# A bitwise threshold search in a mixture-of-experts block: two bits per step in written-out code instead of one bit per step in a loop

## The chip, the cores and the metric

The kernel runs on one core of one Trainium2 chip. The metric is the device time of one execution in microseconds (us). Each core has its own engines, which run side by side and wait for each other through semaphores: TensorE (PE in the profile) for matrix products, VectorE (DVE), ScalarE (ACT), GpSimd (POOL), and SyncE (SP), which here only issues DMAs.

## The reference

The input x is 16 x 256 = 4096 tokens of 128 features. Three residual layers follow each other: experts, attention, experts. What matters here is how an expert layer chooses its tokens:

```python
scores = jax.nn.softmax(xf @ gate_w.T, axis=-1)      # 4096 tokens x 8 experts
vals, idx = jax.lax.top_k(scores.T, k)               # k = 4096 // 8 = 512 tokens for each expert
y = layernorm(xf[idx]) ...                           # then fc1, gelu, fc2, times the score
xf = xf.at[flat_idx].add(out)                        # scattered back and added
x = x + 0.5 * xf_layer                               # the layer as a half residual
```

So for each of 8 experts the 512 tokens with the highest scores are wanted, in no particular order. The block does this twice, once in each expert layer, on different data.

## The kernel before, in words

**An expert layer.** The tokens are normalised (VectorE statistics, ScalarE and VectorE normalising), transposed on TensorE, and multiplied by the gate weights (lines 873 to 882). VectorE turns the logits into probabilities (lines 1228 to 1235); TensorE transposes them (line 890), and VectorE copies them out of PSUM into `score_t`, a tile of 128 partitions x 256 elements (line 1242). In that tile 16 partitions hold the 4096 scores of one expert, so that all 8 experts are handled at once.

**The search.** The probabilities are positive floats, whose order is that of their bit patterns read as integers. The 512th highest score of each expert is found from its highest bit down, 30 bits in all. One step, for one bit, is this:

1. VectorE compares the 256 scores of every partition with the candidate pattern `cand` and counts those that are not below it into `lane_cnt` (line 1252; the count is fetched by an instruction of its own, which the profile calls DVE_READ_ACCUMULATOR). At its end it signals TensorE.
2. TensorE multiplies the counts by a matrix of ones and zeros, `same_bf`, which adds up the 16 partitions of each expert and gives every partition its expert's count (line 896).
3. Meanwhile VectorE computes `seen`, the candidate with the next lower bit set (line 1254).
4. VectorE compares the count with 512; where it is less, the bit has to go (line 1256), and an exclusive or gives the next candidate (line 1258).

Steps 1, 2 and 4 depend on each other, and each waits for a semaphore that the one before raises. The steps are written out five at a time (`UNROLL`) in the body of a hardware loop that turns six times, on VectorE and on TensorE (`Fori`, lines 1249 and 894). At the end of each turn VectorE shifts the table `bits` down by five places (line 1259).

**After the search.** VectorE marks scores above and equal to the threshold (lines 1264 and 1265), breaks ties by running sums, and VectorE and TensorE together turn the marks into row numbers (lines 1269 to 1300, 899 to 922). GpSimd then gathers the chosen rows from the DRAM tensor `table` (line 567), TensorE and ScalarE run the two layers of each expert (lines 944 to 971, 743), VectorE scales (lines 1317, 1320), and GpSimd scatters the results by DMAs that add into `x_mid` or `out` (line 578). Within GpSimd's queue the order is written out: four experts are gathered, then a scatter and a gather alternate.

**Beside the search.** ScalarE computes the rows of `table` (line 720) and the residual's start (line 724), and SyncE stores both (lines 410 and 412). A gather needs the stored table, and a scatter the stored start.

**At the kernel's start** GpSimd builds constants (lines 506 to 537). VectorE's first instruction, in `slot_constants` (line 1194), waits for one of them; the statistics of x (line 1150) follow.

## Time and profile before

| | |
|---|---|
| time, median of 3 runs | 869.0 us (868.12, 869.00 and 871.19) |
| span of the profiled execution | 873.5 us; its own time is not listed apart from the three |
| PE busy | 606.5 us (69%) |
| DVE busy | 485.6 us (56%), 1566 instructions |
| ACT busy | 291.3 us (33%) |
| POOL busy | 232.3 us (27%) |
| expert layer 0, about | 0 to 210 us |
| attention, about | 210 to 670 us |
| expert layer 1, about | 656 to 873 us |

Busy shares are means over stages with different limits. For a change in one stage the views that count are the timeline of that stage and the chain of waits that runs through it: what an engine waits for just before each instruction, and when the things made beside it are wanted.

### The profile page before, as it was taken

What the parts mean: (1) busy time and instruction counts of PE and PEld (TensorE: products, weight loads), DVE (VectorE), ACT (ScalarE), POOL (GpSimd) and SP (SyncE); (2) the same over time, 40 slices, a digit from 0 to 9 for tenths busy, and PEclk for the clock granted to TensorE, in tenths of its full rate; (3) what the DMA queues carried; (4) which work ended last, traced back from release to release, by engine and by line L of the source; (5) the groups of instructions that cost most, each with busy time, mean ns of one, the idle gap of its engine ahead of it and who ended that gap; (6) DMA issues with size and microseconds to landing.
All of it is one profiled execution on the core that took longest, in us unless ns stands there. A gap on an engine that the chain in (4) does not pass through costs nothing.

```text
span 873.5 us, 25189 instructions
## 1 busy us (share of the span) xinstructions
PE 606.5 (69%) x10830; PEld 486.8 (56%) x10830; DVE 485.6 (56%) x1566; ACT 291.3 (33%) x487; POOL 232.3 (27%) x236
## 2 busy tenths in 40 slices
PE   3711899750674689998999889999864711899850
PEld 2700466540332578887888788888753700466540
DVE  7577422223751458586878677768779367422220
ACT  3580144350443133333333333333312580134310
POOL 5000548865344000000000000014220000558764
PEclk9999999985785669899999999999997555599985
DMA  5552123335389745556556445644462442123332
GB/s 134 179 156 60 39 27 43 45 31 109 122 222 232 144 64 99 76 95 82 97 85 101 76 96 80 113 74 103 87 139 68 154 129 70 36 29 45 44 28 21
DMA packets 104604, 79.30 MB, mean 91 GB/s; under 512 B 25753, under 2 KB 97586, under 8 KB 104370
## 3 DMA queue, kind: packets, MB, share of 16 engines
q1 hardware_dynamic: 91058, 62.78, 34.3%
q0 software_dynamic: 13440, 14.95, 11.0%
q8 instruction: 85, 1.39, 0.8%
q14 instruction: 21, 0.17, 0.1%
HBM read 50.64 MB, written 27.01 MB: 89 GB/s over the span
## 4 chain that ended last, share of the span: by engine, by line
PE 38%; DVE 25%; POOL 15%; issue 13%; DMA 6%; ACT 2%; SPq 1%; DVEq 0%; POOLq 0%; ACTq 0%
PE banks L1032 8%; DVE arena L1390 5%; PE banks L1089 5%; POOL out_dram L578 5%; POOL x_mid L578 5%; PE banks L1058 5%; PE banks L1035 4%; POOL arena L567 3%; PE banks L1099 3%; DMA key_parts<-arena 2%; PE banks L873 2%; DVE arena L1150 2%; PE banks L1050 2%; DMA x_mid<-arena 2%; PE banks L896 1%
## 5 line engine op out<-in xcount | busy, mean ns | idle before, releaser
L812 ACT ACTIVATE arena<-banks 128x1024 f32<-128x1024 f32 x96 | 98.3, 1024 | 198.5 <-PE banks L1058 198.5
L1390 DVE TRANSPOSE_TENSOR_REDUCE arena<-banks 128x32 f32<-128x1024 f32 x96 | 120.0, 1250 | 44.9 <-PE banks L1035 37.5
L1032 PE MATMUL banks<-arena 128*128 128x32 bf16 x3072 | 127.8, 194 | 15.3 <-issue 8.0
L1032 PEld LDWEIGHTS banks<-arena 128*128 128x128 bf16 x3072 | 106.9, 101 | 37.7 <-issue 33.8
L567 POOL DMA_INDIRECT arena<-table,arena x64 | 61.7, 964 | 121.2 <-DVE arena L1300 102.7
L1035 PE MATMUL banks<-arena 96*128 96x64 bf16 x1536 | 81.0, 198 | 5.0 <-issue 5.0
L627 POOL COPY arena<-arena 128x576 f32<-128x576 f32 x8 | 5.3, 667 | 290.8 <-PE banks L1089 287.3
L743 ACT ACTIVATE arena<-banks,arena 128x512 f32<-128x512 f32 x64 | 44.0, 687 | 93.4 <-PE banks L961 93.4
L1058 PE MATMUL banks<-arena 128*128 128x64 bf16 x1536 | 64.3, 197 | 3.3 <-issue 3.3
L961 PE MATMUL banks<-arena 128*128 128x512 f32 x128 | 64.2, 637 | 1.8 <-DVE arena L1332 1.8
L1035 PEld LDWEIGHTS banks<-arena 96*128 96x128 bf16 x1536 | 62.0, 101 | 5.8 <-issue 5.8
L1058 PEld LDWEIGHTS banks<-arena 128*128 128x128 bf16 x1536 | 61.4, 101 | 5.8 <-issue 4.1
L971 PE MATMUL banks<-arena 128*128 128x128 f32 x512 | 62.0, 281 | 1.6 <-ACT arena L743 1.6
L971 PEld LDWEIGHTS banks<-arena 128*128 128x128 f32 x512 | 60.6, 198 | 3.2 <-ACT arena L743 3.2
L896 PE MATMUL banks<-arena 128*128 128x1 bf16 x60 | 11.1, 186 | 66.4 <-DVE arena L1252 66.4
L1099 PE MATMUL banks<-arena 128*32 128x128 f32 x1536 | 54.0, 280 | 4.7 <-issue 4.6
L578 POOL DMA_INDIRECT out_dram<-arena x32 | 50.3, 1571 | 25.0 <-DVE arena L1320 8.7
L578 POOL DMA_INDIRECT x_mid<-arena x32 | 50.2, 1568 | 24.4 <-DVE arena L1320 8.6
L1089 PE MATMUL banks<-arena 128*9 128x128 f32 x1536 | 54.1, 282 | 3.6 <-DVE arena L1419 1.4
L1332 DVE TENSOR_SCALAR arena<-banks,arena 128x512 f32<-128x512 f32 x16 | 12.9, 809 | 68.6 <-PE banks L952 68.6
L1317 DVE TENSOR_TENSOR arena<-banks,arena 128x512 f32<-128x512 f32 x16 | 11.1, 691 | 67.4 <-PE banks L971 25.0
L896 PEld LDWEIGHTS banks<-arena 128*128 128x128 bf16 x60 | 6.2, 104 | 71.9 <-DVE arena L1252 71.9
(184 smaller groups left out, 1009.1 us busy)
## 6 DMA issues: line engine op xcount, KB each, us to landing
query_parts<-arena SPq DMA_DIRECT2D x8, 768.0 KB, 5.6
arena<-query_parts SPq DMA_DIRECT2D x16, 384.0 KB
table<-arena SPq DMA_DIRECT2D x2, 2176.0 KB, 9.4
arena<-in_L_ffn_fc2s_dram SPq DMA_DIRECT2D x4, 1024.0 KB, 10.7
arena<-query_parts SPq DMA_DIRECT2D x16, 256.0 KB
arena<-query_parts SPq DMA_DIRECT2D x32, 128.0 KB
key_parts<-arena SPq DMA_DIRECT2D x8, 384.0 KB, 6.0
arena<-query_parts SPq DMA_DIRECT2D x16, 192.0 KB
```

The source lines that it names most:

```text
L567: pool.indirect_dma_start(out=rows[:, s, :], out_offset=None, in_=table[n], in_offset=bass.IndirectOffsetOnAxis(ap=idx[:, s:s + 1], axis=0 ...
L578: pool.indirect_dma_start(out=total[n], out_offset=bass.IndirectOffsetOnAxis(ap=idx[:, s:s + 1], axis=0), in_=osb[:, e % 2, j, :], in_offs ...
L743: nc.scalar.activation(hT[:, e % 2, c, :], psum[:, H_B[k % 2], :], ACT.Gelu_apprx_tanh, bias=b1T[:, e * NC + c:e * NC + c + 1]).then_inc(s ...
L812: nc.scalar.activation(dst, psum[:, 2 * r:2 * r + 2, :].rearrange("p u (h n) -> p u h n", h=H), ACT.Exp, scale=HD ** -0.5).then_inc(s_prob, 1)
L961: pe.matmul(psum[:, H_B[k % 2], :], w1T[:, e, P * c:P * c + P], yT[:, e % 2, :], start=True, stop=True).then_inc(s_h, 1)
L971: last = pe.matmul(o, hT[:, e % 2, c, P * j:P * j + P], w2T[:, e, c, :], start=(c == 0), stop=(c == NC - 1))
L1032: pe.matmul(sc[:, :, 2 * a:2 * a + 2], rel_k[:, y:y + P], q_st[:, r, :, q0 + 2 * a:q0 + 2 * a + 2], start=(a == 0), stop=False, skip_group ...
L1035: last = pe.matmul(sc[:, 2 * g:2 * g + 2, :], k_two[0:96, r, g, L * b + P * kb:L * b + P * kb + P], q_two[0:96, r, g, :, q0:q0 + 32], star ...
L1058: last = pe.matmul(psum[:, 2 * (s % 3) + u, 64 * g:64 * g + 64], m_wts[:, s % 3, col:col + 1].to_broadcast([P, P]), eye2, start=False, sto ...
L1089: end = pe.matmul(psum[32 * j:32 * j + HD + 1, bank, P * u:P * u + P], v_pair[:, buffer, 2 * batch + kb, 4 * u + j, :], probs[:, blk, H * ...
L1099: end = pe.matmul(psum[32 * j:32 * j + 32, bank, P * u:P * u + P], rel_v[:, HD * x:HD * x + 32], probs[:, blk, :, q0:q0 + 4], start=(kb == ...
L1390: step(v.tensor_reduce(mp, psum[:, 2 * (s % 3):2 * (s % 3) + 2, :].rearrange("p u (h n) -> p (u h) n", n=32), AX.X, ALU.max, apply_transpo ...
```

## The change

The search has 15 written-out steps, each of which fixes two bits. In a step the three candidates whose two bits are 01, 10 and 11 are each counted, by three instructions like line 1252 with outputs in three tiles (`marks`) and counts in three columns of `lane_cnt`. The last one signals TensorE, whose matmul has three columns. VectorE then compares three counts with 512 (one instruction over 3 elements), folds the three answers into one pattern `flip` by an exclusive-or reduction (a new instruction), and one exclusive or over 3 elements gives the three candidates of the next step. `seen3`, over 3 elements, is computed while TensorE works, as `seen` was. The loops on both engines, the shift of `bits` and the memsets of `cand` and `bits` ahead of each search are gone. In their place the constants of all steps, `tries` and `undo`, are written once, at the head of VectorE's program, in `digit_tables`: 15 x 4 memsets of 1 or 3 elements, one memset of `fails`, and a copy of 15 elements.

```diff
-    SCORE_BITS, UNROLL = 30, 5
+    SCORE_BITS = 30
+    DIGITS = SCORE_BITS // 2
...
+        tries = place(3 * DIGITS)[0].bitcast(I32).rearrange("p (k j) -> p k j", j=3)
+        undo = place(3 * DIGITS)[0].bitcast(I32).rearrange("p (k j) -> p k j", j=3)
...
-                with pe.Fori(0, SCORE_BITS // UNROLL) as i:
-                    for u in range(UNROLL):
-                        pe.wait_ge(s_mask, i * UNROLL + (n * SCORE_BITS + u + 1))
-                        pe.matmul(psum[:, B_CNT, 0:1], same_bf, lane_cnt[:, 0:1], start=True, stop=True).then_inc(s_cnt, 1)
+                for k in range(DIGITS):
+                    pe.wait_ge(s_mask, n * DIGITS + k + 1)
+                    pe.matmul(psum[:, B_CNT, 0:3], same_bf, lane_cnt[:, 0:3], start=True, stop=True).then_inc(s_cnt, 1)
...
+            def digit_tables():
+                for k in range(DIGITS):
+                    low = 1 << (SCORE_BITS - 2 - 2 * k)
+                    v.memset(undo[:, k, :], low)
+                    for j in range(3):
+                        v.memset(tries[:, k, j:j + 1], (j + 1) * low)
+                last = v.memset(fails, 0)
+                step(last)
+                step(v.tensor_copy(undo[:, :, 1], tries[:, :, 2]))
...
                 if not n:
+                    digit_tables()
                     slot_constants()
...
-                step(v.memset(cand, 1 << (SCORE_BITS - 1)))
-                for u in range(UNROLL + 1):
-                    last = v.memset(bits[:, u:u + 1], 1 << (SCORE_BITS - 1 - u))
...
-                with dve.Fori(0, SCORE_BITS // UNROLL) as i:
-                    s_dve.base = i * PER
-                    for u in range(UNROLL):
-                        v.tensor_scalar(mask_bf, score_t, cand_f, None, ALU.is_ge, ALU.add,
-                                        accum_out=lane_cnt[:, 0:1]).then_inc(s_mask, 1)
-                        step(v.tensor_tensor(seen, cand, bits[:, u + 1:u + 2], ALU.bitwise_xor))
-                        dve.wait_ge(s_cnt, i * UNROLL + (n * SCORE_BITS + u + 1))
-                        step(v.scalar_tensor_tensor(out=flip, in0=psum[:, B_CNT, 0:1], scalar=float(CAP),
-                                                    in1=bits[:, u:u + 1], op0=ALU.is_lt, op1=ALU.mult))
+                marks = (mask_bf, gt_bf, eq_bf)
+                for k in range(DIGITS):
+                    now = tries[:, 0] if k == 0 else cand3
+                    for j in range(3):
+                        last = v.tensor_scalar(marks[j], score_t, now[:, j:j + 1].bitcast(F32), None, ALU.is_ge, ALU.add,
+                                               accum_out=lane_cnt[:, j:j + 1])
+                    last.then_inc(s_mask, 1)
+                    top = now[:, 2:3]
+                    if k + 1 < DIGITS:
+                        step(v.tensor_tensor(seen3, top.to_broadcast([P, 3]), tries[:, k + 1], ALU.bitwise_xor))
+                    else:
+                        step(v.tensor_copy(seen, top))
+                    dve.wait_ge(s_cnt, n * DIGITS + k + 1)
+                    step(v.scalar_tensor_tensor(out=fails, in0=psum[:, B_CNT, 0:3], scalar=float(CAP),
+                                                in1=undo[:, k], op0=ALU.is_lt, op1=ALU.mult))
+                    step(v.tensor_reduce(flip, fails, AX.X, ALU.bitwise_xor))
+                    if k + 1 < DIGITS:
+                        step(v.tensor_tensor(cand3, seen3, flip.to_broadcast([P, 3]), ALU.bitwise_xor))
+                    else:
                         step(v.tensor_tensor(cand, seen, flip, ALU.bitwise_xor))
-                    step(v.tensor_scalar(bits, bits, UNROLL, None, ALU.logical_shift_right))
```

## Rows read from the trace of the kernel before

**Rows 1.** The page's part 4: the chain that ended last, by engine and by line.
```profile
PE 38%; DVE 25%; POOL 15%; issue 13%; DMA 6%; ACT 2%; SPq 1%; DVEq 0%; POOLq 0%; ACTq 0%
PE banks L1032 8%; DVE arena L1390 5%; PE banks L1089 5%; POOL out_dram L578 5%; POOL x_mid L578 5%; PE banks L1058 5%; PE banks L1035 4%; POOL arena L567 3%; PE banks L1099 3%; DMA key_parts<-arena 2%; PE banks L873 2%; DVE arena L1150 2%; PE banks L1050 2%; DMA x_mid<-arena 2%; PE banks L896 1%
```
**Rows 2.** Windows, both searches: stretch and length, busy us (instructions), granted clock, DMA.
```profile
42.54:81.62 39.08, 5.57 (x30) 3.12 (x30) 27.29 (x157) 19.28 (x56) 0.00 (x0) 1.00 0.48 132
698.33:737.53 39.20, 5.57 (x30) 3.12 (x30) 27.30 (x157) 19.29 (x56) 0.00 (x0) 0.50 0.41 111
```
**Rows 3.** Timeline, first step of search one: start us, us, engine, line, op [idle before <-releaser].
```profile
42.12 0.42 DVE L1242 COPY arena<-banks 128x256 f32<-128x256 f32 x1 [0.59 <-PE banks L890]
42.79 0.48 DVE L1252 TENSOR_SCALAR_CACHE_REDUCE arena<-arena 128x256 bf16<-128x256 f32 x1 [0.25 <-DVE arena L1242]
43.20 0.09 DVE L1252 DVE_READ_ACCUMULATOR arena<-arena 128x1 bf16 x1
43.34 0.19 PE L896 MATMUL banks<-arena 128*128 128x1 bf16 x1 [1.26 <-DVE arena L1252]
43.57 0.16 DVE L1256 SCALAR_TENSOR_TENSOR arena<-banks,arena 128x1 int32<-128x1 f32 x1 [0.21 <-PE banks L896]
43.76 0.16 DVE L1258 TENSOR_TENSOR arena<-arena 128x1 int32<-128x1 int32 x1
43.95 0.48 DVE L1252 TENSOR_SCALAR_CACHE_REDUCE arena<-arena 128x256 bf16<-128x256 f32 x1
```
**Rows 4.** Timeline, end of the loop's first turn.
```profile
48.80 0.17 DVE L1259 TENSOR_SCALAR arena<-arena 128x6 int32<-128x6 int32 x1 [0.25 <-DVE arena L1258]
49.54 0.48 DVE L1252 TENSOR_SCALAR_CACHE_REDUCE arena<-arena 128x256 bf16<-128x256 f32 x1 [0.58 <-DVE arena L1259]
```
**Rows 5.** Timeline, what follows search one; copy before search two, and what follows it.
```profile
81.62 0.48 DVE L1264 TENSOR_SCALAR_CACHE_REDUCE arena<-arena 128x256 bf16<-128x256 f32 x1 [0.23 <-DVE arena L1259]
...
697.91 0.42 DVE L1242 COPY arena<-banks 128x256 f32<-128x256 f32 x1 [0.59 <-PE banks L890]
...
737.53 0.48 DVE L1264 TENSOR_SCALAR_CACHE_REDUCE arena<-arena 128x256 bf16<-128x256 f32 x1 [0.23 <-DVE arena L1259]
...
737.94 0.47 DVE L1265 TENSOR_SCALAR_CACHE_REDUCE arena<-arena 128x256 bf16<-128x256 f32 x1
```
**Rows 6.** Lines 1228 and 1233, reductions: duration ns min/median/max.
```profile
L1228 DVE TENSOR_REDUCE arena<-banks x2: 424/424/425, 37.8 to 693.6; 128x32 f32<-128x256 f32 x2
L1233 DVE TENSOR_REDUCE arena<-arena x2: 360/360/360, 40.0 to 695.8; 128x32 f32<-128x256 f32 x2
```
**Rows 7.** Timeline, VectorE's and GpSimd's start; then the memsets ahead of search one.
```profile
4.87 0.19 POOL L526 CAST arena<-arena 128x1 f32<-128x1 int32 x1
5.09 0.15 DVE L1194 CAST arena<-arena 128x1 int32<-128x1 f32 x1 [5.09 <-POOL arena L526]
6.58 1.65 DVE L1150 BATCH_NORM_STATS2 arena<-arena 128x6 f32<-128x128 f32 x8
...
41.42 0.10 DVE L1240 MEMSET arena<- 128x1 int32 x6
```
**Rows 8.** Stores beside the searches and first gathers; a store's size and us to landing.
```profile
61.85 0.36 SPq L412 DMA_DIRECT2D x_mid<-arena  x1
...
93.18 1.22 POOL L567 DMA_INDIRECT arena<-table,arena  x1 [51.17 <-DVE arena L1300]
...
717.65 0.38 SPq L412 DMA_DIRECT2D out_dram<-arena  x1
...
749.00 1.05 POOL L567 DMA_INDIRECT arena<-table,arena  x1 [51.19 <-DVE arena L1300]
...
x_mid<-arena SPq DMA_DIRECT2D x1, 2048.0 KB, 8.7
```
**Rows 9.** VectorE's wait for nothing shown (us, times, longest); timeline, one slowed instruction.
```profile
DVE arena L1343 <- issue: 1.7, 1, 1.7
...
16.37 0.84 DVE L1168 TENSOR_TENSOR arena<-arena 128x8 f32<-128x8 f32 x1
```

More of the change, by code:

```diff
@@ L137, in macaron_block @@
         cand, flip, seen = (place(1)[0].bitcast(I32) for _ in range(3))
-        bits = place(UNROLL + 1)[0].bitcast(I32)
-        lane_cnt = place(1)[0].bitcast(BF16)
+        cand3, seen3, fails = (place(3)[0].bitcast(I32) for _ in range(3))
+        lane_cnt = place(2)[0].bitcast(BF16)
         lane_tot = place(1)[0].bitcast(BF16)
@@ L1246, in expert_layer @@
                 cand_f = cand.bitcast(F32)
-                PER = 3 * UNROLL + 1
-                start = s_dve.n
-                with dve.Fori(0, SCORE_BITS // UNROLL) as i:
-                    s_dve.base = i * PER
-                    for u in range(UNROLL):
-                        v.tensor_scalar(mask_bf, score_t, cand_f, None, ALU.is_ge, ALU.add,
-                                        accum_out=lane_cnt[:, 0:1]).then_inc(s_mask, 1)
-                        step(v.tensor_tensor(seen, cand, bits[:, u + 1:u + 2], ALU.bitwise_xor))
-                        dve.wait_ge(s_cnt, i * UNROLL + (n * SCORE_BITS + u + 1))
-                        step(v.scalar_tensor_tensor(out=flip, in0=psum[:, B_CNT, 0:1], scalar=float(CAP),
-                                                    in1=bits[:, u:u + 1], op0=ALU.is_lt, op1=ALU.mult))
+                marks = (mask_bf, gt_bf, eq_bf)
@@ L1258, in expert_layer @@
                         step(v.tensor_tensor(cand, seen, flip, ALU.bitwise_xor))
-                    step(v.tensor_scalar(bits, bits, UNROLL, None, ALU.logical_shift_right))
-                assert s_dve.n - start == PER
-                s_dve.base = 0
-                s_dve.n = start + PER * (SCORE_BITS // UNROLL)
                 v.tensor_scalar(gt_bf, score_t, cand_f, None, ALU.is_gt, ALU.add, accum_out=lane_tot[:, 0:1])
```

## The prediction

> **What bounds the kernel now.** I read the chain that ended last first [rows 1]. It is spread over many stages. TensorE has 38% of it, VectorE 25%, GpSimd 15%, and no line more than 8%, so no single engine sets the end, and a change has to be priced in its own stage. The search's own matmul, L896, is in the chain with 1%: the search lies on the path.
>
> The windows of the two searches come next [rows 2]. From the end of the score copy to the first instruction behind the search the first takes 39.08 us and the second 39.20 us. In either, VectorE is busy for only 27.3 us and TensorE for 5.57 us. So neither is full; what is paid for is a closed circle of short instructions that wait for each other. GpSimd has no instruction there, and ScalarE 19.3 us of work that nothing in the circle waits for. The two searches ran at different levels of TensorE's clock, 1.00 (2.4 GHz) and 0.50 (1.2 GHz), and yet took the same TensorE time and nearly the same length, so the clock doesn't set this stage.
>
> The timeline of one step shows the circle [rows 3]: the mask starts at 42.79, its accumulator is read at 43.20, the matmul starts at 43.34, the comparison with 512 at 43.57, the exclusive or at 43.76, and the next mask at 43.95. That is a period of 1.16 us for a bit. The end of a turn shows what the loop itself costs [rows 4]: the shift starts at 48.80, 0.25 us after the last exclusive or, and VectorE then idles 0.58 us before the next mask. The last thing to see is that everything else the expert phase needs is early. The residual's start is issued at 61.85 and at 717.65, and such a store lands 8.7 us later, at 70.6 and 726.4; the first gathers start at 93.18 and 749.00 and wait for VectorE's row numbers [rows 8]. The table is stored ahead of it on the same queue.
>
> **The change, part by part.** The search is compared from the start of the score copy to L1264, both ends being there in both kernels.
>
> Before: 81.62 - 42.12 = 39.50 us, and 737.53 - 697.91 = 39.62 us [rows 3, 5]. In this lie 30 masks, 30 matmuls, six shifts and the turns of the loop.
>
> After, one step of two bits, by start-to-start distances:
> - three masks with their accumulator reads. From one mask to its read is 0.41 us (42.79 to 43.20), and where two masks follow each other, L1264 and L1265, the second starts 0.41 us after the first (737.53 to 737.94), with the first one's read at that same moment [rows 3, 5]. I take 0.405 each, 1.215 us; before it was one, 0.405.
> - from the last read over the matmul to the comparison: 43.20 to 43.57, 0.37 us [rows 3]. The matmul has three columns instead of one; in 0.19 us for one column nearly all is fixed, so I add nothing. `seen3` stands where `seen` stood and is done before the matmul; it costs nothing as long as it stays under these 0.37 us, against the 0.15 us that instructions of one element take [rows 7].
> - the comparison over 3 elements, 0.195 us (43.57 to 43.76) [rows 3].
> - the exclusive-or reduction of 3 elements to 1, which has no row. The nearest are reductions of 256 elements, 424 and 360 ns [rows 6], and 0.16 us for an operation on one element [rows 3]. A memset on one element, 0.10 us for six together [rows 7], stands for the lower end, say 0.06 us. Three elements are near one and far from 256, so I take 0.16 and the same 0.035 us to the next, 0.195 us. The ends are 0.06 and 0.40.
> - the exclusive or over 3 elements, 0.195 us (43.76 to 43.95) [rows 3].
>
> The step is 1.215 + 0.37 + 3 x 0.195 = 2.17 us. Fifteen are 32.55 us. Two bits cost 2.31 us before within a turn, so a step alone saves only 0.14 us, 2.1 us for fifteen. The larger part comes from the loop. The first turn adds 0.25 + 0.17 + 0.58 us of idle time and shift, less the usual 0.035 us, 0.97 us [rows 4]. The whole length leaves less for the mean of the five: 39.50 - 0.67 - 30 x 1.16 = 4.0 us, of which the last shift and the loop's exit, 0.17 + 0.23 [rows 4, 5], are 0.4 us, so 3.6 us or some 0.7 us a turn. All of it goes.
>
> Ahead of the first step, the copy's start to the first mask is 0.67 us now (42.12 to 42.79), with 0.25 us of idle time, which the loop's entry leaves [rows 3]; without the loop it is the copy's 0.42 plus 0.035, 0.46 us. So after: 0.46 + 32.55 = 33.0 us. The gains are 39.50 - 33.0 = 6.5 and 39.62 - 33.0 = 6.6 us, 13.1 us together.
>
> The memsets of `cand` and `bits` that go lay beside the transposition of the scores, as the copy waits 0.59 us for TensorE behind them [rows 3]: nothing is gained there.
>
> The new tables stand ahead of VectorE's first instruction, which waits for GpSimd until 5.09 us [rows 7]. They are 61 memsets and a copy. Six memsets took 0.10 us [rows 7], so 61 take about 1 us, and if each needed 0.06 us for itself 3.7 us; with the copy's 0.2 us both are inside 5.09. I take nothing. If each were started alone, 0.1 us apart, they would end about 6.3 us after VectorE's start and cost 1 to 2 us. The written-out program on TensorE waits in the same places as the loop.
>
> VectorE shares something with GpSimd at times: an addition on 8 elements took 0.84 us at 16.37 us, against 0.16 us for the one-element instructions [rows 3, 9]. At the start GpSimd's chain up to 4.87 us is what VectorE waits for, so memsets that held it up would count. The Trainium skill (SBUF — State Buffer, "Who interferes with whom") says that the two share one pair of ports, which is locked for a whole instruction by a VectorE instruction in a two-port mode. By that rule in its worst reading each of the 61 memsets would push GpSimd's chain back; that is the third rival below. In the searches GpSimd does nothing [rows 2], so the two-input instructions added there have nobody to collide with.
>
> Everything behind the search moves forward with it: row numbers, gathers, experts, scatters. The stores beside it have 93.2 - 70.6 = 22.6 us of slack in the first layer and 749.0 - 726.4 = 22.6 in the second [rows 8]; 6.5 are used up. So nothing new becomes late.
>
> Sum: the profiled execution had a span of 873.5 us and should have 873.5 - 13.1 = 860.4. The median of the runs is 869.0, 4.5 us under that span; the same 13.1 us off give 855.9 us.
>
> **Rivals.**
>
> A. Masks don't overlap. If three masks in a row cost their whole duration and the read too, 0.48 + 0.09 = 0.57 us [rows 3], the two added ones cost 0.165 more each, 15 x 2 x 2 x 0.165 = 9.9 us in all: 865.8 us. The Trainium skill (VectorE: DVE Perf Modes, "The DRAIN you can't avoid") says that the next VectorE operation doesn't start until the pipe is empty, which read strictly is this rival. Against it stand L1264 and L1265, 0.41 us apart with durations of 0.48 [rows 5].
>
> B. The reduction is long: at its upper end, 0.40 us instead of 0.195, 30 times, it gives back 6.2 us: 862.1 us. For it speaks that an integer exclusive-or reduction has no row at all; against it that fixed costs of small instructions here are all near 0.16 us.
>
> C. The tables hold up GpSimd: 61 x 0.06 us = 3.7 us more before the first statistics: 859.6 us. For it speaks the slowed addition [rows 9], against it that six such memsets took 0.10 us together [rows 7].
>
> D. Slower: written-out code starves VectorE. A written-out search has some 150 VectorE instructions where the loop had 33, and they have to be fetched while they run. If the sequencer fell behind once in every step by as much as it does at a turn, 0.58 us [rows 4], 30 steps cost 17.4 us: 873.3 us. It decides from 13.1 / 30 = 0.44 us per step. The one pause of VectorE with no releaser shown is 1.7 us in the whole trace [rows 9], though nearly all of VectorE's program is written out; that speaks strongly against it. Once per search it would cost only 3.4 us.
>
> **How the numbers follow.** The forecast 0.82; A 0.04 (865.8); B 0.05 (862.1); C 0.05 (859.6); D 0.03 (873.3). 0.01 is left for a gain that is eaten elsewhere, say by attention's start, to within noise. A measurement can tell about 0.3% from no change, 2.6 us. The forecast's own range is 854.5 to 858: 15 ns in each of the steps' seven distances move it by 3 us, and the runs before lay 0.9 us under and 2.2 us over their median. The low end of the reduction, 0.06 in place of 0.195, would give another 4.0 us, 851.9; I count half of it in. The range takes in C: 853.5 to 860. Faster: 0.82 + 0.04 + 0.05 + 0.05 = 0.96, less 0.01 for combinations, 0.95; same 0.02; slower 0.03.
>
> **What would show it right or wrong.** In the profile after, the stretch from the score copy's start to L1264's counterpart is 33.0 us in both layers. Within a step masks start 0.405 us apart, the reduction lasts about 0.16 us, and the period is 2.17 us, with no idle time between steps. VectorE's cast of `iota_p` still starts near 5.1 us. First gathers start near 86.7 us and near 736. Masks 0.57 us apart would show A, a reduction of over 0.3 us B, a later cast C, idle time without a releaser between steps D. The forecast as a whole is wrong if the searches shrink as said and the end doesn't move by their sum.

## The result, and the profile after

The changed kernel takes 861.97 us in the median of 20 runs (858.69 to 869.44). The kernel before takes 870.65 us over 20 runs (863.47 to 875.38). The ratio is 0.9907, with a 95% interval of 0.9887 to 0.9928, or about 8.1 us less (6.3 to 9.8). Forecast were 13.1 us less, and 855.9 us in a range of 853.5 to 860. The direction was right; the size was 1.6 times too large, and the time lies 2 us above the range.

The first step of the first search, by the timeline on VectorE (start us, us, engine, line, operation, and in brackets the idle time before it with what ended it):

```profile
41.26 0.43 DVE L1256 COPY arena<-banks 128x256 f32<-128x256 f32 x1 [0.78 <-PE banks L895]
41.72 0.48 DVE L1265 TENSOR_SCALAR_CACHE_REDUCE arena<-arena 128x256 bf16<-128x256 f32 x1
42.12 0.09 DVE L1265 DVE_READ_ACCUMULATOR arena<-arena 128x1 bf16 x1
42.12 0.48 DVE L1265 TENSOR_SCALAR_CACHE_REDUCE arena<-arena 128x256 bf16<-128x256 f32 x1
42.52 0.09 DVE L1265 DVE_READ_ACCUMULATOR arena<-arena 128x1 bf16 x1
42.52 0.48 DVE L1265 TENSOR_SCALAR_CACHE_REDUCE arena<-arena 128x256 bf16<-128x256 f32 x1
42.92 0.09 DVE L1265 DVE_READ_ACCUMULATOR arena<-arena 128x1 bf16 x1
42.92 0.16 DVE L1270 TENSOR_TENSOR arena<-arena 128x3 int32<-128x3 int32 x1
43.36 0.16 DVE L1274 SCALAR_TENSOR_TENSOR arena<-banks,arena 128x3 int32<-128x3 f32 x1 [0.28 <-PE banks L900]
43.56 0.16 DVE L1276 TENSOR_REDUCE arena<-arena 128x1 int32<-128x3 int32 x1
43.75 0.16 DVE L1278 TENSOR_TENSOR arena<-arena 128x3 int32<-128x3 int32 x1
43.95 0.48 DVE L1265 TENSOR_SCALAR_CACHE_REDUCE arena<-arena 128x256 bf16<-128x256 f32 x1
```

It answers to [rows 3]. The copy is followed by the first mask 0.46 us later instead of 0.67 us. Three masks start 0.40 us apart, the reduction lasts 0.16 us, and nothing stands idle between steps. One distance differs from the forecast: from the last accumulator read to the comparison it is 0.44 us (42.92 to 43.36), where it was 0.37 us, and VectorE's idle time ahead of it is 0.28 us instead of 0.21 us. The period is 2.23 us.

The windows answer to [rows 2]; each row is a stretch and its length, the busy us of PE, PEld, DVE, ACT and POOL with instructions, the granted clock, the DMA share and GB/s. From top to bottom the kernel falls into its start, search, experts, attention's start, attention, its tail with the next gate, search, experts:

```profile
0.00:41.26 41.26, 22.79 (x106) 21.44 (x106) 27.28 (x196) 18.10 (x46) 11.83 (x31) 1.00 0.53 143
41.26:75.48 34.22, 2.81 (x15) 1.57 (x15) 28.04 (x151) 19.71 (x58) 0.00 (x0) 1.00 0.55 165
75.48:202.27 126.79, 88.83 (x531) 60.15 (x531) 41.04 (x92) 40.16 (x58) 81.17 (x64) 0.91 0.26 35
202.27:279.19 76.92, 37.97 (x200) 21.82 (x200) 35.92 (x137) 27.31 (x52) 29.37 (x28) 0.72 0.75 205
279.19:623.80 344.61, 313.11 (x8923) 278.94 (x8927) 246.33 (x627) 115.44 (x125) 19.61 (x34) 0.93 0.56 90
623.80:691.23 67.43, 43.14 (x484) 40.29 (x483) 47.84 (x166) 20.45 (x44) 8.20 (x15) 0.70 0.45 118
691.23:725.12 33.89, 2.81 (x15) 1.57 (x15) 28.05 (x152) 19.71 (x58) 0.00 (x0) 0.50 0.44 128
725.12:861.90 136.78, 91.13 (x531) 61.16 (x531) 33.64 (x84) 31.24 (x49) 81.13 (x64) 0.77 0.24 32
```

The fifth and the sixth stretch of the kernel before are these:

```profile
284.20:630.70 346.50, 311.24 (x8982) 277.76 (x8983) 245.83 (x627) 114.33 (x125) 20.08 (x35) 0.94 0.55 92
630.70:697.91 67.21, 41.76 (x498) 39.00 (x494) 47.98 (x174) 20.82 (x44) 8.18 (x15) 0.73 0.46 119
```

(Those two begin at attention's first score matmul and its last. By the landmarks of the table further down, the first and the last transposed maximum of attention, the kernel before has 343.1 and 66.7 us.) The searches are 34.22 and 33.89 us long, forecast were 33.0, before they were 39.50 and 39.62: 5.3 and 5.7 us less, 11.0 together. So 2.1 us of what was missing show inside the searches. The other part doesn't show so simply. This profiled execution has a span of 861.9 us, 11.6 less than the profiled one before, which reads like a gain that arrives whole. But that pair is one draw from two distributions 12 and 11 us wide, and the 20 runs on either side say 8.1 us. Some 3 us of the 11.0 (1.2 to 4.7 by the interval of the gain) are lost behind or beside the searches.

A last row, at the kernel's start, tells of the third rival of the prediction; it answers to [rows 7]:

```profile
5.17 0.15 DVE L1210 CAST arena<-arena 128x1 int32<-128x1 f32 x1 [1.72 <-POOL arena L531]
```

VectorE's first dependent instruction starts at 5.17 us, 0.08 us later than before, and VectorE had again been idle before it.

### The profile page after: what moved, and what is told of

It reads as the page before. It is cut to its first block, busy times and chain, and to the rows that moved or that the text cites. A ratio compares the mean times of both kernels' runs of the same rounds, so it can differ in the third digit from the quotient of the medians.

```text
span 861.9 us, 24820 instructions
## 1 busy us (share of the span) xinstructions
PE 602.6 (70%) x10800; PEld 486.9 (56%) x10800; DVE 488.1 (57%) x1602; ACT 292.1 (34%) x487; POOL 231.3 (27%) x236
## 3 DMA queue, kind: packets, MB, share of 16 engines
q0 software_dynamic: 13440, 14.95, 10.8%
## 4 chain that ended last, share of the span: by engine, by line
PE 41%; DVE 24%; POOL 14%; issue 10%; DMA 6%; SPq 2%; ACT 2%; DVEq 0%; POOLq 0%; ACTq 0%
PE banks L1036 9%; PE banks L1093 5%; POOL out_dram L583 5%; POOL x_mid L583 5%; PE banks L1062 5%; DVE arena L1408 5%; DVE arena L1265 5%; PE banks L1039 4%; PE banks L1103 4%; POOL arena L572 3%; PE banks L878 3%; DMA key_parts<-arena 2%; PE banks L887 2%; PE banks L1054 2%; DMA x_mid<-arena 2%
## 5 line engine op out<-in xcount | busy, mean ns | idle before, releaser
L817 ACT ACTIVATE arena<-banks 128x1024 f32<-128x1024 f32 x96 | 98.9, 1031 | 199.4 <-PE banks L1062 199.4
L1036 PEld LDWEIGHTS banks<-arena 128*128 128x128 bf16 x3072 | 106.9, 101 | 38.8 <-issue 35.1
L1062 PEld LDWEIGHTS banks<-arena 128*128 128x128 bf16 x1536 | 62.4, 101 | 7.1 <-issue 5.3
L1103 PE MATMUL banks<-arena 128*32 128x128 f32 x1536 | 57.2, 285 | 4.2 <-issue 3.6
L1335 DVE TENSOR_TENSOR arena<-banks,arena 128x512 f32<-128x512 f32 x16 | 11.1, 692 | 68.5 <-PE banks L975 24.9
L900 PE MATMUL banks<-arena 128*128 128x3 bf16 x30 | 5.6, 187 | 61.2 <-DVE arena L1265 61.2
L1103 PEld LDWEIGHTS banks<-arena 128*32 128x32 f32 x1536 | 43.4, 109 | 7.6 <-issue 5.2
```

What stands on the lines that cost most here:

```text
L817: nc.scalar.activation(dst, psum[:, 2 * r:2 * r + 2, :].rearrange("p u (h n) -> p u h n", h=H), ACT.Exp, scale=HD ** -0.5).then_inc(s_prob, 1)
L1036: pe.matmul(sc[:, :, 2 * a:2 * a + 2], rel_k[:, y:y + P], q_st[:, r, :, q0 + 2 * a:q0 + 2 * a + 2], start=(a == 0), stop=False, skip_group ...
L1062: last = pe.matmul(psum[:, 2 * (s % 3) + u, 64 * g:64 * g + 64], m_wts[:, s % 3, col:col + 1].to_broadcast([P, P]), eye2, start=False, sto ...
L1103: end = pe.matmul(psum[32 * j:32 * j + 32, bank, P * u:P * u + P], rel_v[:, HD * x:HD * x + 32], probs[:, blk, :, q0:q0 + 4], start=(kb == ...
```

## The experiments

There were two questions: why is the step 0.06 us longer than forecast, and where do 3 us of the searches' gain go? All ratios are to the kernel before, run on the same chip in the same set, with a 95% interval. A stage's length is from one profiled execution each.

### The longer step: one_wait and written_one_bit

The comparison with 512 waits for TensorE's count and, since `step` has just been called for `seen3`, for VectorE's own last instruction. In the loop the counts are computed in registers, and the second wait can sit on a register instruction that stands ahead; that it does is read from the code, and no row shows it. What the rows show is that the chain of waits of the loop goes straight from the matmul to the comparison (start us, us, what; the kernel before):

```profile
46.81 0.20 PE banks L896
47.02 0.02 issue
47.04 0.17 DVE arena L1256
```

In the written-out code both waits belong to the comparison, and the chain of the changed kernel shows a queue entry of its own (DVEq) between the two:

```profile
45.30 0.20 PE banks L900
45.50 0.03 issue
45.52 0.02 DVEq L1273
45.55 0.04 issue
45.59 0.17 DVE arena L1274
```

**one_wait** drops the second wait. The reduction, which comes later, waits for a count of VectorE's semaphore that is only reached when `seen3` is done too:

```diff
-                        step(v.tensor_tensor(seen3, top.to_broadcast([P, 3]), tries[:, k + 1], ALU.bitwise_xor))
+                        s_dve.inc(v.tensor_tensor(seen3, top.to_broadcast([P, 3]), tries[:, k + 1], ALU.bitwise_xor))
                     else:
-                        step(v.tensor_copy(seen, top))
+                        s_dve.inc(v.tensor_copy(seen, top))
```

> The changed kernel, with the wait for seen3 (or seen) dropped: its count is still raised, and the reduction's wait covers it. In the changed kernel the comparison with 512 waits for two semaphores at once (a queue entry of its own shows between matmul and comparison), and stands 0.44 us behind the last accumulator read, where it stood 0.37 us in the loop. Theory W (the second wait costs 0.065 us a step): read to comparison falls to 0.37 us, the period from 2.225 to 2.16 us, each search from 34.2 / 33.9 us to 33.2 / 32.9 us, and the kernel gains about 2 us on the changed one. Rival C (three columns instead of one make the count late): the 0.44 us stay, and nothing is gained.

Measured: 858.1 us, ratio 0.9857 (0.981 to 0.9904). The searches are 32.8 us both, 2.5 us less in the two than in the changed kernel; expected were 33.2 and 32.9. From the last accumulator read to the comparison it is 0.37 us again. Its chain of waits shows the matmul and the comparison with nothing but 0.02 us between them:

```profile
45.29 0.20 PE banks L900
45.50 0.02 issue
45.52 0.17 DVE arena L1274
```

The matmul still has three columns, so theory W holds and this run's rival C falls.

**written_one_bit** is the old one-bit step, written out thirty times:

```diff
-                with dve.Fori(0, SCORE_BITS // UNROLL) as i:
...
+                for u in range(SCORE_BITS):
                     v.tensor_scalar(mask_bf, score_t, cand_f, ...).then_inc(s_mask, 1)
                     step(v.tensor_tensor(seen, cand, bits[:, u + 1:u + 2], ALU.bitwise_xor))
-                    dve.wait_ge(s_cnt, i * UNROLL + (n * SCORE_BITS + u + 1))
+                    dve.wait_ge(s_cnt, n * SCORE_BITS + u + 1)
...
-                    step(v.tensor_scalar(bits, bits, UNROLL, None, ALU.logical_shift_right))
```

> The kernel before, with its 30 one-bit steps written out on VectorE and TensorE, no loop and no shift of the bits; the table of 31 words is set by memsets ahead of each search. It tells what the loop was worth and what the two-bit step. By the period of 1.16 us in the loop: 30 x 1.16 + 0.46 = 35.3 us a search, 4.3 us less than before in each, 8.5 us together. Theory W adds 30 x 0.065 = 2.0 us to each search, as the comparison then waits for two semaphores too: 37.2 us, a gain of 4.6 us together, so that two thirds of the changed kernel's gain are the two-bit step's. Rival C: 35.3 us, and the two-bit step is worth only about 2.5 us in both searches.

Measured: 865.71 us, ratio 0.9967 (0.9939 to 0.9995), searches of 37.5 and 37.3 us, near W's number (37.2) and 2 us off C's (35.3). On VectorE's timeline the comparison follows the accumulator read by 0.43 us, with a matmul of one column:

```profile
44.18 0.08 DVE L1247 DVE_READ_ACCUMULATOR arena<-arena 128x1 bf16 x1
44.18 0.15 DVE L1249 TENSOR_TENSOR arena<-arena 128x1 int32<-128x1 int32 x1
44.61 0.16 DVE L1251 SCALAR_TENSOR_TENSOR arena<-banks,arena 128x1 int32<-128x1 f32 x1 [0.28 <-PE banks L895]
```

So the loop's end was worth 2.0 + 2.3 = 4.3 us of the two searches, net of the wait that writing out costs, and the two-bit step the other 79.1 - 4.3 - 68.1 = 6.7 us.

### The missing 3 us: first or second layer?

**after_again** is the changed kernel once more. **layer0_only** and **layer1_only** have the new search in one layer and the old loop in the other (their diffs are an `if n == 0:` or `if n == 1:` around the two versions on both engines, and the memsets of `cand` and `bits` for the layer that keeps the loop).

> The changed kernel unchanged, on the same chip as the next three, to compare them with. Searches of 34.2 and 33.9 us, ratio to before 0.991 by the 20 runs; 0.987 if the 11.0 us that the searches lost reach the end whole.

> The new search in the first expert layer alone, the old loop in the second. Searches of 34.2 and 39.6 us. If everything behind moves with it, 5.3 us are gained (ratio 0.994). Theory G (attention, which lies between, gives part of the first gain back): 2 to 3 us gained (0.997), and the stretch from the reload of x to the second layer's score copy is 2 to 3 us longer than before.

> The new search in the second expert layer alone, the old loop in the first. Searches of 39.5 and 33.9 us. Only gathers, experts and scatters follow it, so both theories expect the whole 5.7 us (ratio 0.9935); less would say that the expert phase itself gives back.

| | searches, us | less than before | ratio (interval) | in us |
|---|---|---|---|---|
| after_again | 34.2, 33.9 | 11.0 | 0.9923 (0.9899 to 0.9947) | -6.7 |
| layer0_only | 34.2, 39.8 | 5.1 | 0.9977 (0.9957 to 0.9997) | -2.0 |
| layer1_only | 38.8, 33.9 | 6.4 | 0.9940 (0.9915 to 0.9966) | -5.2 |

The last column is the ratio times 870 us. All three fall short, after_again by 4.3 us, layer0_only by 3.1, layer1_only by 1.2. That isn't the pattern of theory G alone: with an interval of some 2 us on either, layer0_only and layer1_only can't be told apart, and layer0_only's stretch from the reload of x to the second score copy is 488.5 us, before 487.8, and not 2 to 3 us longer. The experiment is inconclusive on its own. All three kernels carry the new tables, so it can't separate a layer's loss from one that the tables bring with them.

after_again shows why one pair of profiles can't settle this. Its profiled execution has a span of 851.3 us against 861.9 for the same code. Nearly all of that lies in attention (every row is one execution):

| profiled execution | start | search | experts | attention's start | attention | tail | search | experts | span |
|---|---|---|---|---|---|---|---|---|---|
| before | 42.1 | 39.5 | 128.5 | 78.0 | 343.1 | 66.7 | 39.6 | 136.0 | 873.5 |
| after | 41.3 | 34.2 | 126.8 | 76.9 | 344.6 | 67.4 | 33.9 | 136.8 | 861.9 |
| after_again | 41.4 | 34.2 | 129.3 | 77.0 | 333.8 | 67.4 | 33.9 | 134.3 | 851.3 |
| padded | 41.6 | 34.2 | 129.3 | 76.1 | 335.4 | 66.8 | 33.9 | 134.0 | 851.3 |
| before_shifted | 42.1 | 39.6 | 126.6 | 77.1 | 344.9 | 67.5 | 39.6 | 134.2 | 871.6 |
| folded | 41.4 | 30.3 | 128.6 | 78.6 | 344.2 | 68.2 | 30.2 | 134.1 | 855.6 |
| folded_aligned | 41.3 | 30.3 | 129.1 | 76.3 | 340.6 | 67.2 | 30.3 | 135.9 | 851.0 |

The searches of the table repeat to 0.1 us (the loop in layer1_only, 38.8 us where 39.5 stands elsewhere, is an exception that no row was found for). Attention differs by 10.8 us between two executions of the same code. What goes with it is the clock that TensorE is granted. Over attention its mean is 0.93 in the first execution of the changed kernel and 0.96 in after_again; the third 42 us of the stage read in the one and in the other:

```profile
363.20:405.20 42.00, 38.52 (x1112) 34.21 (x1111) 30.38 (x75) 14.03 (x16) 0.67 (x1) 0.96 0.60 92
364.90:406.90 42.00, 39.87 (x1201) 35.84 (x1194) 32.29 (x81) 14.81 (x17) 0.67 (x1) 1.00 0.59 92
```

Of TensorE's two levels the lower is half of the higher, so a mean of 0.93 is 48 us at the lower level and 0.96 is 27 us. If the work goes half as fast there, the 21 us between them are worth some 10 us: an estimate from these two executions, and about the whole difference. The same holds over the single runs: in 99 executions of the kernel before, run beside the experiments, 0.01 more of mean clock goes with 4 us less of time (a straight line through them; the correlation is -0.60). TensorE's idle times differ too. These are those ahead of a score matmul that nothing shown released, us in all, times, longest, of the changed kernel in its first profiled execution:

```profile
PE banks L1036 <- issue: 11.8, 8, 2.6
```

and in after_again:

```profile
PE banks L1036 <- issue: 5.6, 6, 1.4
```

What TensorE waits for there no row names, and whether the idle times bring the lower clock or only go with it was not tested.

### The layout

The tables `tries` and `undo` are placed ahead of all large tiles and take 90 words a partition. So the change moves every later tile by 360 bytes (in the expert layers those behind the search's own tiles by 376). A first trace of that is ScalarE's exponential in attention. Minimum, median and maximum are 1023, 1023 and 1027 ns in the kernel before, and 1025, 1031 and 1037 in the changed one:

```profile
L812 ACT ACTIVATE arena<-banks x96: 1023/1023/1027, 295.2 to 636.0; 128x1024 f32<-128x1024 f32 x96
```

```profile
L817 ACT ACTIVATE arena<-banks x96: 1025/1031/1037, 286.3 to 628.8; 128x1024 f32<-128x1024 f32 x96
```

Three kernels, two of them twice, test whether the layout alone costs time.

**padded** and **padded_again**: the changed kernel with

```diff
         undo = place(3 * DIGITS)[0].bitcast(I32).rearrange("p (k j) -> p k j", j=3)
+        place(128 - 6 * DIGITS)
...
         lane_tot = place(1)[0].bitcast(BF16)
+        place(128 - 4)
```

> The changed kernel, with its new tables padded from 90 to 128 words a partition, and the four words that the search's own tiles grew by to 128, so that all tiles behind them begin at the same offsets modulo 512 bytes as in the kernel before. Nothing of the work differs. Theory L (what is missing between the 11.0 us that the two searches lost in the profile and the 8.1 us that the times show is the shifted layout: ScalarE's exponentials went from 1023 to 1031 ns, others from 690 to 692 ns): exponentials back at 1023 ns, and about 859.5 us where the changed kernel has 862, a ratio to before of 0.987. Rival N (layout is worth nothing; the rest is given back elsewhere or is scatter between executions): exponentials may go back, the ratio stays near 0.991.

> The changed kernel with its tables padded (padded), a second time, on another set of executions. Theory L (the shifted layout costs 2 to 4 us): the searches' 11.0 us reach the end, ratio 0.987. Rival N (the first 0.9863 was scatter): ratio 0.991, as the changed kernel.

**before_shifted** and **shifted_again**: the kernel before with

```diff
         parity = place(1)[0]
+        place(90)
...
         lane_tot = place(1)[0].bitcast(BF16)
+        place(4)
```

> The kernel before, with 90 unused words placed where the change puts its tables and 4 where its search tiles grow, and no other difference. Theory L: 2 to 3 us slower than before (ratio 1.002 to 1.004), exponentials at 1031 ns. Rival N: ratio 1.000; if the exponentials show 1031 ns they hide beside TensorE in attention.

> The kernel before with 90 and 4 unused words (before_shifted) a second time. Theory L: ratio 1.003 to 1.005. Rival N: 1.000.

**before_padded**: the same with 128 words in both places.

> The kernel before with 128 unused words where the tables of the change stand and 128 where its search tiles grow, so that every tile is moved by whole multiples of 512 bytes. Theory L: no change (ratio 1.000), since only the offset within 512 bytes counts. Rival M (any move of the tiles costs): 1.004, as in before_shifted.

| | ratio (interval) | median us |
|---|---|---|
| padded | 0.9863 (0.9823 to 0.9903) | 857.37 |
| padded_again | 0.9886 (0.9829 to 0.9943) | 856.85 |
| before_shifted | 1.0047 (1.0015 to 1.0079) | 872.93 |
| shifted_again | 1.0043 (1.0003 to 1.0083) | 873.59 |
| before_padded | 1.0000 (0.9966 to 1.0035) | 867.91 |

Unused words alone make the kernel before slower by 0.45% in both sets, 3.9 us, and a move by multiples of 512 bytes costs nothing within 0.35%. The changed kernel gains 11.9 and 9.9 us when its tables are padded, around the 11.0 us of the searches, where unpadded it gained 8.1 and 6.7. The exponentials are back at a median of 1023 ns in padded, and are at 1030 ns in before_shifted. Theory L stands; N (no effect) and M (any move) fall. The weight lies on the kernels with unused words alone: the intervals of padded and of the changed kernel (0.9887 to 0.9928) still overlap. one_wait, at the changed kernel's offsets, doesn't bear it out or contradict it: it gains 12.4 us (8.3 to 16.5) where its searches lost 13.5.

The granted clock is an obvious rival, as 0.01 of it goes with 4 us, and it doesn't explain this. before_shifted and shifted_again had mean clocks of 0.8548 and 0.8550 over their runs, and the kernel before beside them 0.8530 and 0.8523: the slower kernels ran at the slightly higher clock.

Where in the kernel the 3 to 4 us sit is another matter. The 8 ns of 96 exponentials are at most 0.8 us. The tail behind attention has 66.7 and 66.8 us in the kernel before and in padded, and 67.4 to 67.5 us at the shifted offsets, another 0.7. The rest was not found; in attention the scatter of single executions would cover it.

**Which offsets?** Four more kernels move tiles of the kernel before. In it attention's tiles begin at 320 bytes modulo 512.

```diff
         parity = place(1)[0]
+        place(96)                      # shift_96; 51 in shift_51, 48 in before_aligned
```

```diff
+        place(10)                      # probs_only
         probs, at_probs = place(3 * 2 * H * P)
...
+        place(6)                       # probs_only; 10 in rest_only, which has only this one
         q_st, at_q = place(2 * H * PT // 2)
```

> The kernel before with 96 unused words (384 bytes) where the tables of the change stand. Theory 64 (tiles must begin at multiples of 64 bytes): ratio 1.000, exponentials at 1023 ns. Rival 512 (at the same offset modulo 512 bytes): 1.004.

> The kernel before with 51 unused words (204 bytes, 12 modulo 64) there, which is by how much the persistent tiles of folded had grown. In folded the exponentials went to 1058 ns. Theory L: at least the 0.45% of the 90 words, and with the longer exponentials perhaps 0.6%. Rival (only the offset of 40 bytes is bad): 1.000.

> The kernel before with the tile of probabilities moved by 40 bytes (and the attention input and key parts that lie in the same place), and 24 bytes behind it, so that the query and key operands, the values and the outputs of attention begin at multiples of 64 bytes as before. Theory E (what ScalarE writes costs: 96 exponentials x 8 ns, 0.8 us at most): exponentials 1031 ns, ratio at most 1.001. Rival D (the key parts' store through a DMA counts): above 1.002.

> The kernel before with the probabilities kept, and everything behind them in attention moved by 40 bytes: query and key operands that DMAs write, values, output tiles. Exponentials 1023 ns. Theory D (DMAs into and out of misaligned tiles take longer, and attention waits for a pair's operands): ratio 1.003 to 1.005. Theory E: 1.000.

probs_only gave a gain of 1.7% that neither theory had expected (its exponentials had a median of 1027 ns), and led to before_aligned:

> The kernel before with 48 unused words (192 bytes) ahead of the later tiles, so that x and all of attention's tiles begin at multiples of 512 bytes; they began at 320 modulo 512. Theory A (a DMA's packets into and out of tiles off a multiple of 128 bytes take longer, and attention waits for them): ratio 0.983, the hardware queue's share in attention near 42% as in probs_only, attention near 332 us. Rival R (in probs_only it was the probabilities' offset against the rest): 1.000.

| kernel, the work as before | probabilities begin at, bytes mod 512 | query, key and value tiles at | ratio (interval) |
|---|---|---|---|
| before, before_padded | 320 | 320 | 1; 1.0000 (0.9966 to 1.0035) |
| shift_96 | 192 | 192 | 0.9995 (0.9966 to 1.0024) |
| before_shifted, shifted_again | 168 | 168 | 1.0047, 1.0043 |
| shift_51 | 12 | 12 | 1.0067 (1.0039 to 1.0094) |
| rest_only | 320 | 360 | 1.0080 (1.0045 to 1.0115) |
| probs_only | 360 | 384 | 0.9826 (0.9778 to 0.9874) |
| before_aligned | 0 | 0 | 0.9868 (0.9832 to 0.9905) |

The order follows the offset of the query, key and value tiles, not that of the probabilities: off a multiple of 64 bytes (168, 12, 360) the kernel is 0.4 to 0.8% slower than at 64 or 192 modulo 256, and on a multiple of 128 bytes (384, 0) 1.3 to 1.7% faster. Theory D's number for rest_only was right in sign and low in size, E's was wrong. Rival R falls. Theory A is borne out in the time (0.983 said, 0.9868 measured), but not in the sign that it gave for its cause: attention had 334.7 us (near 332 said), and the hardware queue's share in it was 47.7%, where near 42% was said and the kernel before has 48.0%.

A part of these differences goes with the granted clock: its mean was 0.8605 in probs_only and 0.8479 in rest_only, beside 0.8523 in the kernel before, and 0.8588 in before_aligned beside 0.8514. By 4 us per 0.01, an estimate from the executions above, that is 3 us of the 15 in probs_only, 3 of the 11 in before_aligned and 2 of the 7 in rest_only. The larger part of each stands at equal clock.

That DMAs pay for it is not shown. From 284 to 630 us, which is about attention in each, the hardware queue's row reads (packets, MB, share of 16 engines' time), in the order before, the changed kernel, rest_only, probs_only:

```profile
q1 hardware_dynamic: 44065, 27.27, 48.7%
```

```profile
q1 hardware_dynamic: 42831, 25.94, 49.5%
```

```profile
q1 hardware_dynamic: 43866, 27.23, 50.7%
```

```profile
q1 hardware_dynamic: 43238, 26.24, 42.3%
```

The stretch holds different bytes in each. From the first to the last transposed maximum, where all have 26.1 or 26.2 MB, the shares are 48.0, 49.8, 49.6 and 43.9%. So packets are short in probs_only. But before_aligned, almost as fast, has 47.7%, and written_one_bit, at the old offsets and with an attention of only 337.8 us, has 50.8%: the times don't follow the share. How much of the effect is the DMAs', and how much is that of engines which read and write these tiles, stays open.

The Trainium skill (DMA: Bandwidth & Descriptors, "How a descriptor splits into AXI transactions") says that a descriptor which doesn't start at a multiple of 256 bytes begins its first transaction at the boundary below its start, and that the bytes fetched ahead of the start still cost beats of 32 bytes. If descriptors start where the tiles do, 12 would by that rule cost less than 192, and 384 (128 modulo 256) more than 320 (64 modulo 256). The measured order is the other way round in both pairs, and the measurement decides.

### A shorter search: folded, folded_padded, folded_aligned

**folded** takes one_wait and lets the comparison's own accumulator add up the three answers, so that the reduction goes. A fourth count, of a column of zeros, is always under 512 and contributes 12582912.0, which puts the sum in the low bits of the float; the next exclusive or shifts it into place, and `tries` already holds the pattern that cancels the rest:

```diff
-                    step(v.scalar_tensor_tensor(out=fails, in0=psum[:, B_CNT, 0:3], scalar=float(CAP),
-                                                in1=undo[:, k], op0=ALU.is_lt, op1=ALU.mult))
-                    step(v.tensor_reduce(flip, fails, AX.X, ALU.bitwise_xor))
+                    step(v.scalar_tensor_tensor(out=four, in0=psum[:, B_CNT, 0:4], scalar=float(CAP),
+                                                in1=weigh, op0=ALU.is_lt, op1=ALU.mult, accum_out=miss))
...
-                        step(v.tensor_tensor(cand3, seen3, flip.to_broadcast([P, 3]), ALU.bitwise_xor))
+                        step(v.scalar_tensor_tensor(out=cand3, in0=miss.bitcast(I32).to_broadcast([P, 3]),
+                                                    scalar=SCORE_BITS - 2 - 2 * k, in1=seen3,
+                                                    op0=ALU.logical_shift_left, op1=ALU.bitwise_xor))
```

> One wait as in one_wait, and the reduction gone: the comparison's accumulator sums the three answers (with a fourth constant column that puts the sum in the low bits of a float), and the next exclusive or shifts the sum into place. Comparison, reduction, exclusive or stood 0.195 us apart each; comparison, accumulator read and next operation should stand about 0.14 and 0.12 us apart, so 0.13 us less a step, 3.9 us for thirty, and with the 2 us of the wait 5.9 us below the changed kernel (ratio to before about 0.984). Rival: the accumulator read of so short an instruction waits until it has ended (0.16 us), and only the wait's 2 us and some 2 us more are gained.

Measured: 855.79 us, ratio 0.9835 (0.9805 to 0.9865); searches of 30.3 and 30.2 us, 18.6 us less than before. From the comparison to the next operation it is 0.21 us (0.09 to the accumulator read, 0.12 more), where 0.26 were expected and the changed kernel has 0.39:

```profile
43.43 0.16 DVE L1279 SCALAR_TENSOR_TENSOR arena<-banks,arena 128x4 f32<-128x4 f32 x1 [0.21 <-PE banks L901]
43.52 0.08 DVE L1279 DVE_READ_ACCUMULATOR arena<-banks,arena 128x1 f32 x1
43.64 0.16 DVE L1282 SCALAR_TENSOR_TENSOR arena<-arena 128x3 int32<-128x3 int32 x1
```

Its tables take 51 words, which puts all later tiles at 12 bytes modulo 64, and it too loses some 4 us of 18.6 (14.4 arrive, 11.7 to 17.0 by the interval). **folded_padded** fills them up to 128 words, and **folded_aligned** to 176, so that later tiles begin at multiples of 512 bytes.

> The folded search (one wait, no reduction) with its tables padded to 128 words. Searches of 30.3 and 30.2 us, 18.6 us less than before together. Theory L: ratio 0.979, about 851.5 us. Rival N: 0.982 to 0.983, as folded.

> folded_padded with the same 192 bytes more, so that later tiles begin at multiples of 512 bytes. Searches of 30.3 us. Theory A: both gains add, ratio 0.979 - 0.017 = 0.962, about 837 us. Rival R: 0.979.

folded_padded: 850.05 us, ratio 0.9792 (0.9738 to 0.9846), that is 18.1 of the 18.6 us, theory L's number. folded_aligned: 845.12 us, ratio 0.9712 (0.9677 to 0.9746), 25 us under the kernel before and 17 under the changed one. It is 8 us short of what the best offset alone (probs_only) and the search would add up to (theory A's 837 us), and 5 us short of what before_aligned's 0.9868 and the search's 18.6 us would. Each of these ratios has an interval of 3 us or more to either side, so that the two gains add only in part is likely and not shown; rival R (0.979) falls.

## Why the prediction was right or wrong

**What bounds the search.** Right: a circle of short dependent instructions. The two searches, at granted clocks of 1.00 and 0.50, again have nearly the same length, 34.22 and 33.89 us.

**Masks, reduction, comparison, exclusive or.** Right within 0.01 us each: 0.40 us from mask to mask (0.405 said), reduction 0.156 us in the median (0.16 said). Rival A, that masks don't overlap, fell, as did B and D. The sentence of the Trainium skill (VectorE: DVE Perf Modes, "The DRAIN you can't avoid") that the next operation doesn't start until the pipe is empty, read strictly, isn't how these masks behave: with durations of 0.48 us they start 0.40 us apart, which fits the exception in the same paragraph, that an operation which isn't held starts earlier.

**From the last read over the matmul to the comparison.** This step was wrong. It was taken over from the loop as 0.37 us and is 0.435 us. The working looked at the matmul's columns and at whether `seen3` was hidden, and not at how many waits the comparison itself carries. Written out, both lie on the comparison, and a queue entry stands between matmul and comparison that the loop doesn't have. That is 0.065 us x 30 = 2.0 us, and one_wait gives them back, with 0.5 us more. So theory W is shown from both sides: the wait taken away with three columns, and added with one.

**The loop.** Of the 13.1 us the working gave the loop 8.9 (all but twice 2.1). Writing out the one-bit search saved 4.3 us net; its 60 second waits of 0.065 us are another 3.9, and 8.2 is about what was read off. So the size of the loop's cost was right, and what replaced it was not free. The forecast of 33.0 us is what one_wait reaches (32.8).

**The tables at the start.** Right that they are hidden: VectorE's first dependent instruction is 0.08 us later, and rival C's 3.7 us don't exist; the worst reading of the rule on the shared ports didn't come true. But "I take nothing" missed something small on the other side: the copy of the scores starts 0.8 us earlier. In the seven executions of the stage table the start is 41.3 to 41.6 us with the tables and 42.1 without. The 0.8 us arise where the prediction had seen a collision, at 16.37 us. In the kernel before, GpSimd has an addition at 16.29 us, just ahead of VectorE's two, which take 0.84 and 0.75 us (first line). In the changed kernel GpSimd's starts at 16.68 us, behind the first of VectorE's two, and they take 0.24 and 0.17 us (the other lines):

```profile
16.29 0.90 POOL L546 TENSOR_TENSOR arena<-arena 8x384 bf16<-8x384 f32 x1
16.39 0.24 DVE L1172 TENSOR_TENSOR arena<-arena 128x8 f32<-128x8 f32 x1
16.66 0.17 DVE L1173 TENSOR_TENSOR arena<-arena 128x8 f32<-128x8 f32 x1
```

Two other small instructions are slowed instead, but all in all less is lost. By 20.5 us VectorE is 0.88 us ahead (the next statistics start at 20.47 and not 21.35), and stays so up to the copy. That GpSimd's later start is the cause was not tested.

**"Everything behind the search moves forward with it".** This step failed, and by the central values it is the larger miss. The order of the work indeed moves: the first gathers start at 87.05 and 736.60 us, forecast were 86.7 and near 736. That they lie so near has luck in it, as the first had 0.8 us from the start that nobody forecast, and the second a pair of executions that favours the changed kernel. The prediction had itself said that it would be wrong as a whole if the end didn't move by the searches' sum. The step weighed instructions and waits only. `place` gives out addresses in order, and two tables of together 90 words ahead of the large tiles put all of them at 168 instead of 320 bytes modulo 512. Alone that costs 0.45%, some 4 us, twice measured. By which engine or queue it costs them stays open. The sum with both corrections: 13.1 - 2.0 = 11.1, less 4 leaves 7 us, or 8 with the 0.8 us of the start, where 8.1 and 6.7 were measured.

**The base.** The three runs shown had a median of 869.0 us and the 20 one of 870.65. That widened the miss in absolute time by 1.6 us, from 4.4 to 6.1. The range allowed for the spread of three runs, and single executions of this kernel spread over 12 us.

## What to carry to other kernels

When a diff adds or resizes a tile, work out which later tiles change their offset, and pad to a multiple of the alignment they had (here starts at 192 and 320 modulo 512 took the same time, at 0 and 384 less, off a multiple of 64 more), before any instruction is counted. When a loop is written out, list for each instruction on the critical circle how many semaphores it waits for: a wait that an earlier instruction absorbed can come back, here 0.065 us a time; a later instruction on the same engine can often carry it. And where executions of the same code spread by more than the effect, stage lengths that repeat to 0.1 us show the part inside a stage, but the part outside needs many runs, and the granted clock of each run beside its time.

## What the runs showed that I had not expected

- Forty-eight unused words ahead of the large tiles, and nothing else, make the kernel before 1.3% faster (0.9868, 0.9832 to 0.9905): as much as the whole change does (0.9907, 0.9887 to 0.9928), or more.
- Sixty memsets at the start took 1.7 us of VectorE's queue (0.89 to 2.59 us), 0.03 us each, and ran beside GpSimd's chain: its cast at 4.87 us started 0.01 us later, and VectorE's first dependent instruction 0.08 us.
- A comparison with an accumulator over 4 elements hands its sum on in 0.21 us, where comparison and reduction took 0.39 us start to start.
- Attention's length differs by 11 us between two executions of the same program (333.8 and 344.6 us), together with a granted clock of 0.96 and 0.93.
